# Adjacency product with residual and layer norm: products of a shell grouped four times per batch

## What was changed

Only step tables change. The groups (R, 0) and (R, 1) of a shell are now issued at one step (26, 36, 45, 53), where before they stood at 26, 29, 33, 37, 45, 45, 48, 54. The copies of the products and their transposes back, the sums of degrees, roots, reciprocals, the scaling, the layer norm's steps, the lag of the mirrors and the lag of the row sums are moved as well.

```diff
--- before.py
+++ after.py
@@ -55,7 +55,7 @@
         return next(f for f, (i, s, ts) in enumerate(FILLS) if (i, s) == (I, S) and t in ts)
 
 
-    MIRROR_LAG = 6
+    MIRROR_LAG = 5
 
     def rows_needed(I, S, t):
         return 1 + max(n for n in range(NR) if ROWS[n][1:3] == (I, S) and (I < S or ROWS[n][3] < t))
@@ -72,11 +72,11 @@
 
 
     NG = NS * (NS // 2)
-    GROUP_AT = [26, 29, 33, 37, 45, 45, 48, 54]
+    GROUP_AT = [26, 26, 36, 36, 45, 45, 53, 53]
     GROUPS_AT = [[(g // (NS // 2), g % (NS // 2)) for g in range(NG) if GROUP_AT[g] == s] for s in range(2 * NF)]
 
-    TURN_Y = [NF + 13, NF + 20]
-    COPY_YT = [NF + 12, NF + 18]
+    TURN_Y = [NF + 17, NF + 19]
+    COPY_YT = [NF + 17, NF + 17]
 
 
     ENTRIES = sorted([(step % NF, step < NF, "mirror", (I, S, t)) for step, I, S, t in MIRRORS]
@@ -105,10 +105,10 @@
         return isinstance(b, int) and b == 0
 
 
-    SUM_AT, ROOT_AT, INVERT_AT, SCALE_AT = [18, 28, 35, 43], [21, 29, 36, 45], [20, 28, 36, 43], [16, 29, 41, 45]
-    ROW_SUM_LAG = 4
-    POOL_SCALE, POOL_ADD, POOL_CENTRE = 15, 24, 28
-    DVE_TOTALS, DVE_SQUARES, STD_AT = 26, 29, 34
+    SUM_AT, ROOT_AT, INVERT_AT, SCALE_AT = [18, 27, 33, 42], [20, 28, 36, 44], [21, 29, 40, 44], [14, 30, 41, 49]
+    ROW_SUM_LAG = 3
+    POOL_SCALE, POOL_ADD, POOL_CENTRE = 14, 17, 25
+    DVE_TOTALS, DVE_SQUARES, STD_AT = 25, 33, 35
     LOGITS_FIRST, LOGITS_RATE = 3, 2
 
     ctx = ExitStack()
```

## The program it belongs to

```python
Ws = 0.5 * (W + jnp.swapaxes(W, -1, -2))          # W is adj, 8 x 2048 x 2048
A = jax.nn.sigmoid(U @ U.T)
K = Ws * A[None, :, :]
d = jax.lax.rsqrt(jnp.maximum(K.sum(axis=-1), 1e-12))
K = K * d[:, :, None] * d[:, None, :]
y = w_scale * jnp.einsum('bnm,bmc->bnc', K, x)
h = x + y
out = (h - mean(h)) / sqrt(var(h) + 1e-5)          # over the channels
```

## Where the time went without the edit

| what | value |
|---|---|
| time, median of 3 (lowest to highest) | 542.56 us (541.61 to 548.08) |
| profiled execution: its time, its span | 547.57 us, 545.8 us |
| ScalarE busy | 278.7 us (51%) |
| GpSimd busy | 212.8 us (39%) |
| product matmuls (L695), busy | 231.8 us |
| chain that ended last, on TensorE | 94% |

### One profiled run, no edit

How to read it: one execution, slowest core, us unless ns; L and a number is a source line. 1 busy time by engine, 2 the same in 40 slices (tenths; PEclk the granted TensorE clock), 3 DMA queues, 4 the chain that set the end, 5 groups by cost and what they waited for, 6 DMA issues and landing times.

```text
span 545.8 us, 11328 instructions
## 1 busy us (share of the span) xinstructions
PE 523.1 (96%) x3248; PEld 319.6 (59%) x3248; DVE 346.5 (63%) x913; ACT 278.7 (51%) x892; POOL 212.8 (39%) x188
## 2 busy tenths in 40 slices
PE   3899999999999999999999999999999999999992
PEld 3244486556666676657564765667666657476530
DVE  2233367666777667847775777667785778477516
ACT  5545575446655464727543754546463745275510
POOL 0011114041844266433834194327552473329300
PEclk9655579999999999999999999999999999999997
DMA  8327459699996999699969999799969996998021
GB/s 251 114 72 249 156 202 371 223 268 332 359 352 200 329 352 366 197 335 336 374 208 310 348 368 314 240 333 348 366 183 345 339 378 203 319 344 282 12 66 38
DMA packets 145087, 147.13 MB, mean 270 GB/s; under 512 B 54960, under 2 KB 104112, under 8 KB 145072
## 3 DMA queue, kind: packets, MB, share of 16 engines
q1 hardware_dynamic: 145072, 146.95, 83.5%
HBM read 142.74 MB, written 4.19 MB: 269 GB/s over the span
## 4 chain that ended last, share of the span: by engine, by line
PE 94%; DVE 2%; ACT 2%; DMA 1%; issue 0%; DVEq 0%; ACTq 0%
PE Y L695 41%; PE FB L648 25%; PE MB L672 20%; PE Y L619 3%; PE Y L616 3%; PE MB L682 1%; ACT HY L382 1%; DMA K<-in_L_gnn_U 1%; PE FB L606 1%; ACT K L399 0%; DVE HY L552 0%; DVE HY L550 0%; DVE HY L544 0%; DVE sq_sum L554 0%; DVE total L546 0%
## 5 line engine op out<-in xcount | busy, mean ns | idle before, releaser
L695 PE MATMUL Y<-K,Z 128*64 128x512 f32 x1024 | 231.8, 598 | 0.0
L399 ACT ACTIVATE K<-MB 128x512 f32<-128x512 f32 (+3 forms) x288 | 149.4, 524 | 102.0 <-PE MB L672 100.2
L314 POOL TENSOR_TENSOR K<-K,A 128x512 f32<-128x512 f32 x96 | 122.0, 1278 | 169.1 <-DVE K L490 168.4
L490 DVE TENSOR_TENSOR FB<-FB,K 128x512 f32<-128x512 f32 (+1 forms) x224 | 126.9, 580 | 87.9 <-PE FB L648 85.6
L672 PE MATMUL MB<-ident,K 128*128 128x128 f32 x960 | 144.2, 278 | 1.5 <-ACT K L399 1.4
L695 PEld LDWEIGHTS Y<-K,Z 128*64 128x64 f32 x1024 | 68.6, 136 | 124.1 <-issue 124.1
L497 DVE CUSTOM_DVE_ANT_0 K<-FB,A 128x512 f32<-128x512 f32 (+1 forms) x224 | 126.4, 575 | 7.7
L648 PE MATMUL FB<-ident,L 128*128 128x128 f32 x768 | 119.9, 286 | 0.0
L672 PEld LDWEIGHTS MB<-ident,K 128*128 128x128 f32 x960 | 114.4, 143 | 3.4 <-issue 3.1
L648 PEld LDWEIGHTS FB<-ident,L 128*128 128x128 f32 x768 | 90.7, 145 | 29.2 <-issue 22.4
L490 DVE TENSOR_TENSOR K<-FB,K 128x512 f32<-128x512 f32 x96 | 66.0, 688 | 62.8 <-PE FB L648 62.8
(11 more groups left out here) (64 smaller groups left out, 198.7 us busy)
## 6 DMA issues: line engine op xcount, KB each, us to landing
K<-in_adj SPq DMA_DIRECT2D x80, 1024.0 KB, 8.9
L<-in_adj SPq DMA_DIRECT2D x96, 512.0 KB, 6.7
Z<-in_x SPq DMA_DIRECT2D x32, 128.0 KB, 6.8
HY<-in_x SPq DMA_DIRECT2D x8, 512.0 KB, 8.9
out<-HY SPq DMA_DIRECT2D x7, 512.0 KB, 4.9
out<-HY SPq DMA_DIRECT2D x2, 256.0 KB, 2.6
K<-in_L_gnn_U SPq DMA_DIRECT2D x1, 128.0 KB, 3.0
ws<-in_L_gnn_w_scale SPq DMA_DIRECT2D x1, 0.5 KB, 3.5
```

The source lines that it names most:

```text
L314: pool.tensor_tensor(K[:, I, S, t, :], K[:, I, S, t, :], A[:, a_at[n]:a_at[n + 1]], ALU.mult).then_inc(pool_joined, 1)
L399: act.activation(K[:, S, I, t, 0:P * w], MB[:, j % NMB, 0:P * w], ACT.Copy, accum_out=deg_parts[:, W * S + t, part:part + 1]).then_inc(mir ...
L490: dve.tensor_tensor(goal, bank, own, ALU.add).then_inc(add_done, 1)
L695: last = pe.matmul(Y[C * h:C * (h + 1), k, :], Z[:, W * R + t, :], K[:, R, 2 * k + h, t, :], start=(R == 0 and t == 0), stop=(R == NS - 1 ...
```

## Forecast, written ahead of the run

TensorE, busy 523.1 us or 96% of the span, was taken to bound the kernel. Fewer switches save 6.7 us and the end gives back about 2.7: net 4.0 us less, 538.5 us, range 534 to 546.

## Timing with the edit

The kernel now needs 6.8% more time.

The changed kernel takes 580.97 us (median of 4, 578.99 to 581.41) against 542.58 us before: a ratio of 1.0678, with a 95% interval of 1.0603 to 1.0753. It is slower by 6.8%, where 538.5 us was forecast. Single times of the kernel before lie near 542 or near 547 us, and its profiled execution (547.57 us) is one of the longer ones: the profiled executions have spans of 579.6 and 545.8 us, 33.8 us apart, and the traces account for these and not for the 38.4 us between the medians.

A forecast was written before the change was run, and what follows sets the result against it.

The forecast's parts named there:

- fewer switches: TensorE between products and transposes: each run of products fewer saves 0.29 us, 23 of them 6.7 us in all.
- given back at the end: Last shell: first transpose starts 3.44 us of products later, less 0.70 us of former idling, about 2.7 us.
- New waits should be few: TensorE's waits under the new order: VectorE falls back less than the banks hold; no time added to the sum.
- The check on VectorE: Longest stretch between products, ten steps: VectorE, 1.2 us per step against 1.0, falls back 2 us, under three FB banks.
- its less likely outcome: Longer stretches: TensorE waits 1.5 us per batch for bank or mirror's row, about 549 us; slower by over 2%: 0.07.
- The mirrors' lag: Longest stretch between products: the mirrors' lag of five steps is a tighter place than the banks; no time given.

## Review

### Why the prediction was wrong

It forecast 538.5 us, from 6.7 us saved by fewer switches, 2.7 us given back at the end, and few new waits. The kernel took 580.97 us.

**The main cause.** The products of the last shell's first half were moved from step 48 to 53, past the step where TensorE first needs the square (1,1). Before the change that square landed 1.3 us ahead of its use. With 3.44 us of products less in front, TensorE waits for it in seven batches, 2.4 to 3.1 us each, 18.9 us in total, and in three of them the granted clock behind the wait falls towards half (0.63 to 0.71 over the next 2.5 to 2.9 us), which costs some 4.9 us more. Three runs show it. That one group moved in the kernel before took it to 571.0 us, with 17.6 us of waits; put back in the changed kernel it took that from 581.0 to 557.2 us, with none left; and asking for the square one load earlier, with all groups as changed, gave 560.3 us, with 3.0 us of waits.

The Trainium skill, "TensorE: Matmul & The Clock Gate", section "HAM oscillation — how this bites in real kernels", describes a kernel in which each wait for a DMA makes the next matmuls run slow. This trace agrees for three of its seven waits, of 2.42, 2.90 and 3.14 us: behind the longest the granted clock was 0.74 and then 0.50. Behind the other four, of 2.45 to 2.88 us, it stayed at 1.00.

**The step that failed** is "New waits should be few": the sum has nothing for waits. It looked at VectorE, the banks and the mirrors, and never at the loads. The page before showed the DMA engines busy for nine tenths in slice after slice, and the trace shows the 1.3 us directly: issue, landing, first use. That TensorE waited for nobody was read as room to move its work; it only meant that this load was just covered.

**The check on VectorE failed too.** It took VectorE to fall back by 2 us over ten steps, less than the three banks hold, from means over a batch (1.2 us of work per step against 1.0 us). In the changed kernel TensorE loses 0.87 + 0.70 us per batch where VectorE holds the banks; the prediction had such waits, 1.5 us per batch, only as its less likely outcome, at 549 us. VectorE's work is not even: behind step 26 stand the rows of a diagonal square and the reductions of the layer norm. With only the pairing of the first two shells' groups put into the kernel before, it took 591.2 us, 8.2% more. Moving those reductions (step 26 to 25, step 29 to 33) is among what the change does beside the pairing, though no run moves them alone; in the changed kernel the same stretch holds 0.87 us of lost time per batch, and about 6 with the pairing alone. So the moved steps were no mere company, and they don't fit the old places: with all groups back and the other steps as changed the kernel took 638.9 us. The mirrors' lag, called the tighter place, cost nothing in the changed kernel; but in each of the three runs with the moved steps and a group of shell 0 back at step 29, TensorE waited some 22 us for the row sums that a mirror needs.

**What held.** Fewer switches do save their 0.29 us each. In the changed kernel the chain has a run of 32 at 7.02 us, twelve transposes ahead of it at 0.109 us each, and four behind it at 0.60 us in place of 0.44:

```profile
270.50 1.31 PE FB L648 x12
271.81 7.02 PE Y L695 x32
278.82 0.60 PE FB L648 x4
```

The stretch from the run that starts at 256.69 to the next at 271.74, 15.05 us, is what its work adds up to: 7.02 us for the run, 72 transposes at 0.109 us, and 0.15 us for the switch back. The end held in its mechanism as well: both halves are transposed together and VectorE's two chains follow (the changed kernel's timeline):

```profile
564.27 1.42 PE L682 MATMUL FB<-ident,HY 128*128 128x128 f32 x8
...
565.07 0.69 DVE L542 TENSOR_TENSOR HY<-FB,s_out 128x512 f32<-128x512 f32 x1 [13.00 <-PE FB L682]
...
570.80 0.68 DVE L542 TENSOR_TENSOR HY<-FB,s_out 128x512 f32<-128x512 f32 x1
```

From the last run at step 26 to the end the kernel takes 55.7 us (from 523.9) against 52.9 us (from 492.9) before: 2.8 us more. The forecast has 2.7 us for the later start and takes off two switches on the way, 2.2 in all; the rest is about what the stretch behind step 26 loses to VectorE, 16.02 us (523.88 to 539.90) for 15.27 us of work.

**The sum.** Between the first and the last run at step 26 lie seven batches, 440.6 us after against 410.0 before: 30.6 us more. Three switches fewer per batch: 7 x 0.87 = 6.1 us less. Waits for the square: 18.9 us. Time beyond that of the work in the stretches behind steps 26 and 36, where VectorE holds the banks: 0.87 + 0.70 us per batch against 0.19 before, 7 x 1.38 = 9.7 us. That leaves 8.1 us. The lower clock behind the waits is 4.9 us of it: without their wait the three batches concerned last 61.1 to 61.2 us and the others 59.5 to 59.8, and the kernel with the two loads swapped, whose batches all last 59.5 to 59.8 us without their wait, is shorter by 4.9 us more over the seven than its waits shrank. Of the last 3.2 us, some 2.4 lie around the wait for the square: the stretch from 240.16 to 256.69, with no lost clock, takes 16.53 us for 2.88 us of wait and 13.30 of work, 0.35 us over. What they are stays open. With 2.8 us at the end and 0.4 us at the start it is the 33.8 us between the two spans.

### What to carry to other kernels

An engine at 96% that waits for nobody is covering for the others: before its filler work is moved, take for each load and each bank behind the move the time from landing (or release) to first use, and compare it with the work that leaves. Here 1.3 us stood against 3.44 us. Means of busy time over a batch don't show this. In software-pipelined lists that were set together each entry may be what hides another's wait, so undoing half of a change can be slower than either whole: here 638.9 us, against 542.6 and 581.0.

The busy time of matmuls is a poor guide in this: it rose from 523.1 to 532.3 us for the same instructions in the slower kernel. The Trainium skill, "Perfetto Trace Analysis", section "Identifying the Most-Contended Engine", says that matmul busy time is not a good measure of how close a kernel is to its limit, and the trace agrees, with 9.2 us more of busy time for no more work.

### What the runs showed of the hardware

A wait of TensorE can cost more than its length, but not each time, and the length does not decide it. In the changed kernel waits of 2.42, 2.90 and 3.14 us were followed by a granted clock of 0.63 to 0.71 over the next 2.5 to 2.9 us, and cost 1.6 to 1.7 us more each; waits of 2.45, 2.46, 2.68 and 2.88 us were followed by 1.00. With the two loads swapped, waits of up to 0.7 us were followed by runs of 32 at the usual 7.09 us. Two waits of 1.39 and 2.15 us with work between them, in the kernel with only the pairing, were followed by a granted clock of 0.61.

The issue of a 1 MB load can itself hold the load queue: the median of the 80 is 0.5 us before and 0.6 us after, and this one took 5.37 and 4.85 us on the queue, with the DMA engines full. The next load in the list went out at 297.17 and 312.26 us, right behind it.
